# Second attention of an AdaLN/MoE block: the sixteen slot products added by accumulating TensorE transposes, without folds on GpSimd and VectorE

## The chip, the cores and the metric

The kernel runs on one core of one Trainium2 chip. The metric is the device time of one execution in microseconds (us), the median of three runs.

## The reference

Two layers over x of 8 sequences x 128 tokens x 128 features. Layer 0 is a modulated linear map, an attention over tokens with 16 heads, and a mixture of eight experts of which the router keeps two. Layer 1 is the one that matters here: a modulated projection, an attention over the 16 heads inside each token, an output projection, and another mixture of experts. Cut to the second attention:

```python
kx = modulated_linear(x, s, k_aff_w, k_aff_b, k_w, k_b).reshape(B, N, 16, 8)
q = k = v = kx
scores = einsum('bnhd,bnjd->bnhj', q, k) / sqrt(8)
A = softmax(scores, axis=-1)
out = einsum('bnhj,bnjd->bnhd', A, v).reshape(B, N, 128)
out = modulated_linear(out, s, o_aff_w, o_aff_b, o_w, o_b)
```

then `logits`, softmax, top 2 of 8 and `x + sum_e comb_e * (gelu(xf @ w1_e) @ w2_e)`. All is float32.

## The kernel before

It is one program with a hand-written instruction stream for each engine; semaphores named in the code set what waits for what, and each engine goes through its own stream in order. The layers' experts run as 16 jobs each (8 experts, 2 halves of 512 tokens) in which TensorE multiplies, ScalarE applies GELU, VectorE splits and weighs, GpSimd splits weights and accumulates.

The second attention lies between the two expert layers. Tokens of one sequence b (128 of them) sit on the partitions, and the sixteen heads with eight numbers each lie along the row. For each cyclic distance s ("slot") between a head and its partner, the row of values shifted by s is multiplied with the weights of that slot; the sum of the sixteen products is the attention's output. VectorE makes the 9 near slots (`near_values`, L1008), GpSimd the 7 far ones (L1106), both into `prod` (the tile `probs` of the rows, two buffers by the parity of b). Of sequences 2q and 2q+1 the scores, the maxima and the exponentials are made together (`head_products` L963, `near_scores` L970, `maxima` L976, `less_maximum` L983, exponential on ScalarE, `exponentials_sum` L989, `inverse` L994, `weights` L999 and L1000), interleaved on VectorE with the near products of the pair before.

TensorE adds the slots and transposes at once: each slot's 128x128 block is the stationary operand, the identity the moving one, and the products accumulate in one bank (L256 is the helper `mm`; in the rows these are `bank<-const,probs`). Ahead of that some slots are folded on other engines: GpSimd adds far slots 12 to 14 onto 9 to 11 for every b (L1113), and VectorE adds near slots 5 to 8 onto 1 to 4 for b of 5, 6 and 7 (`fold`, L1017). So TensorE adds 13 blocks for b of 0 to 4 and 9 for the last three. Then ScalarE reads the bank with a scale (`att_read`), TensorE multiplies with the output weights (`output`, `bank<-early,const`), ScalarE adds the bias (`mo`), and TensorE makes the router's `logits` (`bank<-const,mo`), each one or two sequences behind. A buffer of `prod` is written anew only after `att_mm` of the sequence two before. After the last logits TensorE goes on with the experts of layer 1 (three chunks of three products, four products of zeros as filling, `keep_warm`, then the second products, which need the split GELU result `g_lo`).

Of the kernel before, what the change touches and what calls it, by code (L numbers as in the profile page):

```python
# [6 lines left out]
BATCH, SEQ, D = 8, 128, 128  # L7
# [49 lines left out]
ROUTE_AFTER = (5, 8)  # L57
WMOD_AFTER = (20, 24)
MAX_AFTER = 1
NEAR_SLOTS = list(range(NEAR))  # L60
FAR_LEFT = list(range(NEAR, NEAR + 3)) + list(range(NEAR + 6, H1))
START_FILL = (1, 4)
FOLDED = BATCH - 3
LAG = 2


def program(nc, cond_pack, proj_pack, x_t, const_pack, sel_pack, w_layer0, w_layer1, out):
    with ExitStack() as ctx:
# [3 lines left out]
        def sem(name):  # L72
            return ctx.enter_context(nc.semaphore(name))
# [89 lines left out]
        def u_copy(blk, n):  # L163
# [25 lines left out]
            sem("w_done"), sem("h_mm"), sem("gelu_done"), sem("lo_done"), sem("y_mm"))  # L189
        cb_mm, cb_read, weighted_done, acc_done, x1_done = (  # L190
            sem("cb_mm"), sem("cb_read"), sem("weighted_done"), sem("acc_done"), sem("x1_done"))
        kx_dup, far_sum, near_sum = sem("kx_dup"), sem("far_sum"), sem("near_sum")
        kx_mm, sub_done, soft_exp, a_done, prod_near, prod_far = (
            sem("kx_mm"), sem("sub_done"), sem("soft_exp"), sem("a_done"), sem("prod_near"), sem("prod_far"))
        near_done, doubled, far_done = sem("near_done"), sem("doubled"), sem("far_done")
# [58 lines left out]
        def _(pe):  # L254
            def mm(dst, lhs, rhs, start=True, stop=True, **kw):
                return nc.tensor.matmul(dst, lhs, rhs, start=start, stop=stop, **kw)  # L256
# [278 lines left out]
            for b in range(BATCH):  # L535

                if b >= 2:
                    pe.wait_ge(att_read, b - 1)
                pe.wait_ge(far_sum, b + 1)
                near = NEAR_SLOTS if b < FOLDED else NEAR_SLOTS[:5]  # L540
                for s in FAR_LEFT + near:
                    if s == near[0]:
                        pe.wait_ge(*((prod_near, b + 1) if b < FOLDED else (near_sum, b - FOLDED + 1)))
                    m = mm(bank[3 + b % 2][:, 0:128], prod[:, b % 2, 128 * s:128 * (s + 1)], C("ident"),
                           start=s == FAR_LEFT[0], stop=s == near[-1])
                m.then_inc(att_mm, 1)
                if b >= 1:
                    output(b - 1)
                if b >= 2:
                    logits(1, b - 2)  # L550
# [175 lines left out]
        def _(dve):  # L726
# [282 lines left out]
                                view(near_weights[:, b % 2, :, :], 0, [[H1, NEAR], [1, H1], [0, D1]]),  # L1009
                                view(kx2[:, b, :], 0, [[D1, NEAR], [D1, H1], [1, D1]]), ALU.mult).then_inc(prod_near, 1)  # L1010

            def fold(b):

                if b >= FOLDED:
                    dve.wait_ge(prod_near, b + 1)
                    first, second = (prod[:, b % 2, 128 * n:128 * (n + 4)] for n in (1, 5))
                    v.tensor_tensor(first, first, second, ALU.add).then_inc(near_sum, 1)  # L1017


            s = head_products(0)  # L1020
            near_scores(0, s)
            s = maxima(0)
# [1 line left out]
            for q in range(BATCH // 2 - 1):  # L1024
                s = head_products(q + 1)
                w = exponentials_sum(q)
                near_scores(q + 1, s)
                w = inverse(q, w)
                w = weights(q, w)
                near_values(2 * q, w)  # L1030
                s = maxima(q + 1)
                fold(2 * q)
                near_values(2 * q + 1, w)
                less_maximum(q + 1, s)
                fold(2 * q + 1)
            q = BATCH // 2 - 1
            w = exponentials_sum(q)
            w = inverse(q, w)
            w = weights(q, w)
            for b in (2 * q, 2 * q + 1):  # L1040
                near_values(b, w)
                fold(b)
            split_output(1, 0)
            routing(1)
            experts(1)
# [2 lines left out]
        @block.gpsimd  # L1048
        def _(pool):
            p = nc.gpsimd  # L1050


            p.memset(val[:], 0.0).then_inc(val_zero, 1)
            pool.wait_ge(val_zero, 1)
            p.memset(view(val[:], 16, [[512, BATCH], [129, GROUPS], [32, 4]]), 1.0).then_inc(val_clear, 1)

            def split_weights(k):

                if k >= 2 * E:
                    return  # L1060
                width = 2 * CHUNKS[k // E] * 128
                pool.wait_ge(ld_w[k % 2], 16 * (k // 2 + 1))
                if slot_free(k) is not None:
                    pool.wait_ge(y_mm, END_CHUNK[slot_free(k) * HALVES + HALVES - 1])
                at = slice(weight_slot(k), weight_slot(k) + width)
                p.tensor_copy(w_hi[:, at], raw[:, k % 2, 0:width]).then_inc(pool_chain, 1)
                pool.wait_ge(pool_chain, k + 1)
                p.tensor_tensor(w_lo[:, at], raw[:, k % 2, 0:width], w_hi[:, at].bitcast(F32),  # L1068
                                ALU.subtract).then_inc(w_done, 1)

            def accumulate(j):
                layer, _, half = JOBS[j]
                tokens = slice(half * HALF, (half + 1) * HALF)
                pool.wait_ge(weighted_done, j + 1)
                before = xhs if j < HALVES else x1
                if j >= 1:
                    pool.wait_ge(acc_done, accumulated(j) - 1)
                p.tensor_tensor(x1[:, tokens], before[:, tokens], weighted[:, j % 2, :], ALU.add).then_inc(acc_done, 1)  # L1078

            def layer_of_experts(layer):  # L1080
                for e in range(E):
                    k = layer * E + e

                    if layer == 0 and e in (1, 2, 4):
                        split_weights({1: 6, 2: 7, 4: 8}[e])
                    elif layer == 1:
                        split_weights(k + 2)
                    for half in range(HALVES):
                        if by_gpsimd(k * HALVES + half):
                            accumulate(k * HALVES + half)  # L1090

            for k in range(6):
                split_weights(k)
                if k == 0:
                    pool.wait_ge(ld_const, 32)
                    for w, name in enumerate(("wk_t", "wo_t")):
                        p.tensor_tensor(wsq[:, w, :], C(name), C(name), ALU.mult).then_inc(wsq_done, 1)
            layer_of_experts(0)
            split_weights(E + 1)
            for b in range(BATCH):  # L1100
                i = b % 2
                pool.wait_ge(a_done, b // 2 + 1)
                if b >= 2:
                    pool.wait_ge(att_mm, b - 1)

                p.tensor_tensor(prod[:, i, NEAR * 128:].rearrange("p (s h d) -> p s h d", s=H1 - NEAR, h=H1),  # L1106
                                view(amat[:, b // 2 % 2, b % 2, :, :], H1 * NEAR, [[H1, H1 - NEAR], [1, H1], [0, D1]]),
                                view(kx2[:, b, :], D1 * (H1 - 1), [[-D1, H1 - NEAR], [D1, H1], [1, D1]]),
                                ALU.mult).then_inc(prod_far, 1)

                pool.wait_ge(prod_far, b + 1)
                first, second = (prod[:, i, 128 * n:128 * (n + 3)] for n in (NEAR, NEAR + 3))
                p.tensor_tensor(first, first, second, ALU.add).then_inc(far_sum, 1)  # L1113
            pool.wait_ge(kx_mm, HALVES)
            layer_of_experts(1)

# [84 lines left out]
```

## Time and profile before

| what | value |
|---|---|
| median of 3 runs | 335.48 us (333.29 to 336.73) |
| profiled execution | 336.82 us, its span 334.9 us |
| busy share of the span | TensorE 83%, VectorE 68%, ScalarE 50%, GpSimd 32% |
| mean granted TensorE clock | 0.806 |
| second attention, in the span | about 172 to 227 us |

The profiled execution's own time has 1.9 us around its span. The granted clock is given as a share of full speed: 1.00 is 2.4 GHz, 0.50 is 1.2 GHz. An idle time in brackets names the engine that ended it. A float32 product leaves two records per matmul (184 records for the 5 x 13 + 3 x 9 = 92 blocks), a transpose leaves one.

### The profile page before, as it was taken

The numbers are of one execution on the slowest core, as the hardware profiler recorded it, in microseconds if no ns is written. First come the engines' busy times: TensorE is split into PE (matmuls) and PEld (weight loads), VectorE is DVE, ScalarE is ACT, GpSimd is POOL, SyncE is SP. The second block draws the span as 40 slices with busy tenths as digits, with TensorE's granted clock in tenths as the row PEclk, the third lists the DMA queues.
The fourth block names the chain that finished last, engine by engine and source line by source line (L and its number), as shares of the span: only waits on it lengthen the run. The fifth ranks groups of instructions, "written<-read, shape, count | busy, mean of one in ns | idle before, by whom it ended". The sixth has DMA issues, their size and how long they took to land.

```text
span 334.9 us, 4517 instructions
## 1 busy us (share of the span) xinstructions
PE 278.5 (83%) x1593; PEld 205.4 (61%) x1593; DVE 228.1 (68%) x382; ACT 167.5 (50%) x335; POOL 106.2 (32%) x84
## 2 busy tenths in 40 slices
PE   6859599888888889999950379688999999999993
PEld 1446466655665557677630369685767777777771
DVE  2199645555634877767798999987676657566664
ACT  1036344444433846777614122227657776776771
POOL 4283000000000056373520633791063652553110
PEclk9655555555556979999995587799999999999997
DMA  7633000000000002120020000002002201000001
GB/s 170 215 95 93 3 0 3 2 0 2 2 0 2 0 0 75 52 65 0 1 65 0 0 1 0 2 0 65 0 1 63 66 0 63 0 2 0 1 2 64
DMA packets 3158, 9.82 MB, mean 29 GB/s; under 512 B 366, under 2 KB 366, under 8 KB 3070
## 3 DMA queue, kind: packets, MB, share of 16 engines
q1 hardware_dynamic: 3134, 9.52, 9.8%
q8 instruction: 13, 0.21, 0.3%
q14 instruction: 11, 0.08, 0.1%
HBM read 8.99 MB, written 0.52 MB: 28 GB/s over the span
## 4 chain that ended last, share of the span: by engine, by line
PE 66%; DVE 18%; ACT 5%; issue 4%; POOL 3%; DMA 3%; ACTq 0%; DVEq 0%; POOLq 0%
PE bank L256 65%; DVE negm L825 5%; DMA early<-in_cond_pack 3%; DVE early L963 2%; DVE val L970 2%; POOL probs L1106 2%; POOL probs L1113 1%; DVE g_lo L925 1%; ACT L560 1%; ACT val L560 1%; DVE cbs L934 1%; ACT probs L560 1%; ACT g_hi L560 1%; DVE bank L989 1%; ACT bank L560 1%
## 5 line engine op out<-in xcount | busy, mean ns | idle before, releaser
L925 DVE TENSOR_TENSOR g_lo<-bank,g_hi 128x512 fp32r<-128x512 f32 x96 | 66.2, 691 | 42.7 <-ACT bank L560 41.5
L1078 POOL TENSOR_TENSOR x<-x,weighted 128x512 f32<-128x512 f32 x26 | 33.6, 1293 | 78.9 <-DVE weighted L912 58.8
L560 ACT ACTIVATE g_hi<-bank 128x512 fp32r<-128x512 f32 x64 | 38.3, 599 | 28.9 <-PE bank L256 28.9
L256 PE MATMUL bank<-const,probs 128*128 128x128 f32 x184 | 27.7, 320 | 22.8 <-POOL probs L1113 22.8
L256 PE MATMUL bank<-g_hi,w_hi 128*128 128x512 f32 x96 | 41.7, 434 | 4.2 <-DVE g_lo L925 3.8
L256 PEld LDWEIGHTS bank<-const,probs 128*128 128x128 f32 x184 | 26.6, 233 | 23.3 <-POOL probs L1113 16.4
L256 PE MATMUL bank<-mo_hi,w_hi 128*128 128x512 f32 x96 | 38.5, 401 | 0.4 <-DVE mo_lo L803 0.4
L560 ACT ACTIVATE bank<-bank 128x512 f32<-128x512 f32 x64 | 38.0, 594 | 0.0
L256 PE MATMUL bank<-g_hi,w_lo 128*128 128x512 f32 x96 | 37.7, 393 | 0.0
L256 PE MATMUL bank<-mo_hi,w_lo 128*128 128x512 f32 x96 | 37.7, 393 | 0.0
L256 PE MATMUL bank<-mo_lo,w_hi 128*128 128x512 f32 x96 | 37.6, 392 | 0.0
L256 PE MATMUL bank<-g_lo,w_hi 128*128 128x512 f32 x96 | 37.6, 392 | 0.0
L825 DVE TENSOR_REDUCE negm<-bank 128x4 f16<-128x512 f32 x32 | 19.9, 690 | 20.0 <-PE bank L256 20.0
L1078 POOL TENSOR_TENSOR x<-xhs,weighted 128x512 f32<-128x512 f32 x2 | 2.6, 1276 | 91.7 <-DVE weighted L909 91.7
L1068 POOL TENSOR_TENSOR w_lo<-raw,w_hi 128x512 fp32r<-128x512 f32 (+1 forms) x16 | 29.8, 1860 | 1.3
L560 ACT ACTIVATE g_hi<-bank,const 128x512 fp32r<-128x512 f32 x32 | 22.2, 693 | 14.8 <-PE bank L256 13.4
L256 PEld LDWEIGHTS bank<-g_hi,w_hi 128*128 128x128 f32 x96 | 18.2, 190 | 16.7 <-issue 9.4
L560 ACT ACTIVATE hi<-bank 128x512 f16<-128x512 f32 x16 | 9.4, 597 | 36.9 <-PE bank L256 35.6
L1106 POOL TENSOR_TENSOR probs<-val 128x896 f32<-128x896 f32 x8 | 14.0, 1747 | 30.3 <-DVE val L999 28.5
L560 ACT ACTIVATE probs<-bank 128x512 f32<-128x512 f32 x33 | 17.2, 616 | 11.6 <-PE bank L256 11.6
L934 DVE TENSOR_SCALAR cbs<-bank 128x512 f32<-128x512 f32 x32 | 21.8, 682 | 1.3 <-PE bank L256 1.3
L560 ACT ACTIVATE bank<-bank,const 128x512 f32<-128x512 f32 x32 | 21.1, 660 | 0.0
(138 smaller groups left out, 484.9 us busy)
## 6 DMA issues: line engine op xcount, KB each, us to landing
raw<-in_w_layer SPq DMA_DIRECT2D x8, 512.0 KB, 3.6
raw<-in_w_layer SPq DMA_DIRECT2D x8, 256.0 KB, 2.8
early<-in_cond_pack SPq DMA_DIRECT2D x1, 1145.6 KB
xT<-in_x_t SPq DMA_DIRECT2D x1, 512.0 KB, 10.6
out_t<-x SPq DMA_DIRECT2D x2, 256.0 KB, 2.6
const<-in_const_pack SPq DMA_DIRECT2D x1, 469.0 KB, 11.2
projp<-in_proj_pack SPq DMA_DIRECT2D x1, 449.5 KB, 9.8
selp<-in_sel_pack SPq DMA_DIRECT2D x1, 64.0 KB, 11.2
```

What stands on the lines that cost most here:

```text
L256: return nc.tensor.matmul(dst, lhs, rhs, start=start, stop=stop, **kw)
L560: return nc.scalar.activation(dst, src, func, **kw)
L825: v.tensor_reduce(negm[:, b % 2, :, 32 * r + 16:32 * r + 17], bank[3 + r][:].rearrange("p (g t) -> p g t", g=GROUPS), AX.X, ALU.max, negat ...
L925: v.tensor_tensor(g_lo[:, c % 3, :], bank[1 + c % 3][:], g_hi[:, c % 3, :].bitcast(F32), ALU.subtract).then_inc(lo_done, 1)
L934: v.tensor_scalar(cbs[:, j % 2, :], bank[5 + j % 2][:], scale, None, ALU.mult).then_inc(cb_read, 1)
L963: return mark(v.tensor_tensor(dots.rearrange("p (t s c) -> p t s c", t=2, s=NEAR), view(bank[1 + q // 2], 256 * (q % 2), [[128, 2], [0, NE ...
L970: v.tensor_reduce(gram[:, :, 0:NEAR, 0:H1], dots.rearrange("p (t s h d) -> p t s h d", t=2, s=NEAR, h=H1), AX.X, ALU.add).then_inc(near_do ...
L989: return mark(v.tensor_reduce(total, amat[:, q % 2, :, :, :].rearrange("p t s h -> p t h s"), AX.X, ALU.add))
L1068: p.tensor_tensor(w_lo[:, at], raw[:, k % 2, 0:width], w_hi[:, at].bitcast(F32), ALU.subtract).then_inc(w_done, 1)
L1078: p.tensor_tensor(x1[:, tokens], before[:, tokens], weighted[:, j % 2, :], ALU.add).then_inc(acc_done, 1)
L1106: p.tensor_tensor(prod[:, i, NEAR * 128:].rearrange("p (s h d) -> p s h d", s=H1 - NEAR, h=H1), view(amat[:, b // 2 % 2, b % 2, :, :], H1 ...
L1113: p.tensor_tensor(first, first, second, ALU.add).then_inc(far_sum, 1)
```

## The change

The folds on both engines, and their semaphores `far_sum` and `near_sum`, are gone. TensorE adds all sixteen slots itself, near ones first, then the far ones, each by a matmul in transpose mode (`is_transpose=True`) that accumulates in the same bank. Nothing is put in to fill TensorE's time: the stage has, as before, no products of zeros.

```diff
@@ -57,10 +57,7 @@
 ROUTE_AFTER = (5, 8)
 WMOD_AFTER = (20, 24)
 MAX_AFTER = 1
-NEAR_SLOTS = list(range(NEAR))
-FAR_LEFT = list(range(NEAR, NEAR + 3)) + list(range(NEAR + 6, H1))
 START_FILL = (1, 4)
-FOLDED = BATCH - 3
 LAG = 2
 
 
@@ -189,7 +186,7 @@
             sem("w_done"), sem("h_mm"), sem("gelu_done"), sem("lo_done"), sem("y_mm"))
         cb_mm, cb_read, weighted_done, acc_done, x1_done = (
             sem("cb_mm"), sem("cb_read"), sem("weighted_done"), sem("acc_done"), sem("x1_done"))
-        kx_dup, far_sum, near_sum = sem("kx_dup"), sem("far_sum"), sem("near_sum")
+        kx_dup = sem("kx_dup")
         kx_mm, sub_done, soft_exp, a_done, prod_near, prod_far = (
             sem("kx_mm"), sem("sub_done"), sem("soft_exp"), sem("a_done"), sem("prod_near"), sem("prod_far"))
         near_done, doubled, far_done = sem("near_done"), sem("doubled"), sem("far_done")
@@ -536,13 +533,13 @@
 
                 if b >= 2:
                     pe.wait_ge(att_read, b - 1)
-                pe.wait_ge(far_sum, b + 1)
-                near = NEAR_SLOTS if b < FOLDED else NEAR_SLOTS[:5]
-                for s in FAR_LEFT + near:
-                    if s == near[0]:
-                        pe.wait_ge(*((prod_near, b + 1) if b < FOLDED else (near_sum, b - FOLDED + 1)))
-                    m = mm(bank[3 + b % 2][:, 0:128], prod[:, b % 2, 128 * s:128 * (s + 1)], C("ident"),
-                           start=s == FAR_LEFT[0], stop=s == near[-1])
+                for n in range(H1):
+                    if n == 0:
+                        pe.wait_ge(prod_near, b + 1)
+                    elif n == NEAR:
+                        pe.wait_ge(prod_far, b + 1)
+                    m = mm(bank[3 + b % 2][:, 0:128], prod[:, b % 2, 128 * n:128 * (n + 1)], C("ident"),
+                           start=n == 0, stop=n == H1 - 1, is_transpose=True)
                 m.then_inc(att_mm, 1)
                 if b >= 1:
                     output(b - 1)
@@ -1009,14 +1006,6 @@
                                 view(near_weights[:, b % 2, :, :], 0, [[H1, NEAR], [1, H1], [0, D1]]),
                                 view(kx2[:, b, :], 0, [[D1, NEAR], [D1, H1], [1, D1]]), ALU.mult).then_inc(prod_near, 1)
 
-            def fold(b):
-
-                if b >= FOLDED:
-                    dve.wait_ge(prod_near, b + 1)
-                    first, second = (prod[:, b % 2, 128 * n:128 * (n + 4)] for n in (1, 5))
-                    v.tensor_tensor(first, first, second, ALU.add).then_inc(near_sum, 1)
-
-
             s = head_products(0)
             near_scores(0, s)
             s = maxima(0)
@@ -1029,17 +1018,14 @@
                 w = weights(q, w)
                 near_values(2 * q, w)
                 s = maxima(q + 1)
-                fold(2 * q)
                 near_values(2 * q + 1, w)
                 less_maximum(q + 1, s)
-                fold(2 * q + 1)
             q = BATCH // 2 - 1
             w = exponentials_sum(q)
             w = inverse(q, w)
             w = weights(q, w)
             for b in (2 * q, 2 * q + 1):
                 near_values(b, w)
-                fold(b)
             split_output(1, 0)
             routing(1)
             experts(1)
@@ -1107,10 +1093,6 @@
                                 view(amat[:, b // 2 % 2, b % 2, :, :], H1 * NEAR, [[H1, H1 - NEAR], [1, H1], [0, D1]]),
                                 view(kx2[:, b, :], D1 * (H1 - 1), [[-D1, H1 - NEAR], [D1, H1], [1, D1]]),
                                 ALU.mult).then_inc(prod_far, 1)
-
-                pool.wait_ge(prod_far, b + 1)
-                first, second = (prod[:, i, 128 * n:128 * (n + 3)] for n in (NEAR, NEAR + 3))
-                p.tensor_tensor(first, first, second, ALU.add).then_inc(far_sum, 1)
             pool.wait_ge(kx_mm, HALVES)
             layer_of_experts(1)
```

TensorE, where sequences 6 and 7 of the second attention are added (`bank3` takes 6, `bank4` takes 5 and 7; `bank5` and `bank6` are the output projection's). Before, from the logits ahead of the output of 4 on:

```order
L256 MATMUL bank6<-early,const 128x128 [waits mo_done,att_read]
L256 MATMUL bank7<-const,mo 128x8 [waits mo_done]
L256 MATMUL bank4<-const,probs 128x128 [waits far_sum,att_read]
L256 MATMUL bank4<-const,probs 128x128 x3
L256 MATMUL bank4<-const,probs 128x128 [waits near_sum]
L256 MATMUL bank4<-const,probs 128x128 x4
L256 MATMUL bank5<-early,const 128x128 [waits mo_done,att_read]
L256 MATMUL bank7<-const,mo 128x8 [waits mo_done]
L256 MATMUL bank3<-const,probs 128x128 [waits far_sum,att_read]
```

After, the same place:

```order
L253 MATMUL bank6<-early,const 128x128 [waits mo_done,att_read]
L253 MATMUL bank7<-const,mo 128x8 [waits mo_done]
L253 MATMUL bank4<-const,probs 128x128 [waits prod_near,att_read]
L253 MATMUL bank4<-const,probs 128x128 x8
L253 MATMUL bank4<-const,probs 128x128 [waits prod_far]
L253 MATMUL bank4<-const,probs 128x128 x6
L253 MATMUL bank5<-early,const 128x128 [waits mo_done,att_read]
L253 MATMUL bank7<-const,mo 128x8 [waits mo_done]
L253 MATMUL bank3<-const,probs 128x128 [waits prod_near,att_read]
```

The wait on a folded sum ahead of the first block became a wait on the near product; nine blocks in a row depend on it, and seven on the far product.

VectorE, end of the second attention (L983 is `less_maximum` of the last pair, L802 the split for the experts). Before:

```order
L983 TENSOR_TENSOR val<-val,bank0 128x512 [waits prod_far,dve_chain]
L1017 TENSOR_TENSOR probs<-probs 128x512 [waits prod_near]
L989 TENSOR_REDUCE bank0<-val 128x32 [waits soft_exp]
L994 RECIPROCAL bank0<-bank0 128x32 [waits dve_chain]
L999 TENSOR_TENSOR val<-val,bank0 128x2x112 [waits dve_chain]
L1000 TENSOR_TENSOR bank0<-val,bank0 128x288
L1008 TENSOR_TENSOR probs<-bank0,val 128x1152 [waits att_mm,dve_chain]
L1017 TENSOR_TENSOR probs<-probs 128x512 [waits prod_near]
L1008 TENSOR_TENSOR probs<-bank0,val 128x1152 [waits att_mm,dve_chain]
L1017 TENSOR_TENSOR probs<-probs 128x512 [waits prod_near]
L802 CAST mo_hi<-mo 128x512 [waits mo_done]
L803 TENSOR_TENSOR mo_lo<-mo,mo_hi 128x512 [waits dve_chain]
```

After (the numbers of the lines are three lower):

```order
L980 TENSOR_TENSOR val<-val,bank0 128x512 [waits prod_far,dve_chain]
L986 TENSOR_REDUCE bank0<-val 128x32 [waits soft_exp]
L991 RECIPROCAL bank0<-bank0 128x32 [waits dve_chain]
L996 TENSOR_TENSOR val<-val,bank0 128x2x112 [waits dve_chain]
L997 TENSOR_TENSOR bank0<-val,bank0 128x288
L1005 TENSOR_TENSOR probs<-bank0,val 128x1152 [waits att_mm,dve_chain] x2
L799 CAST mo_hi<-mo 128x512 [waits mo_done]
L800 TENSOR_TENSOR mo_lo<-mo,mo_hi 128x512 [waits dve_chain]
```

The three folds are gone, and the near products of 6 and 7 follow each other directly.

GpSimd, last three sequences and the first weight split of layer 1. Before:

```order
L1106 TENSOR_TENSOR probs<-val 128x896 [waits att_mm,a_done]
L1113 TENSOR_TENSOR probs<-probs 128x384 [waits prod_far]
L1106 TENSOR_TENSOR probs<-val 128x896 [waits att_mm,a_done]
L1113 TENSOR_TENSOR probs<-probs 128x384 [waits prod_far]
L1106 TENSOR_TENSOR probs<-val 128x896 [waits att_mm,a_done]
L1113 TENSOR_TENSOR probs<-probs 128x384 [waits prod_far]
L1066 CAST w_hi<-raw 128x1024 [waits y_mm,ld_w_even,kx_mm]
L1068 TENSOR_TENSOR w_lo<-raw,w_hi 128x1024 [waits pool_chain]
```

After, with the split ahead of the stage as well:

```order
L1052 CAST w_hi<-raw 128x1024 [waits y_mm,ld_w_odd]
L1054 TENSOR_TENSOR w_lo<-raw,w_hi 128x1024 [waits pool_chain]
L1092 TENSOR_TENSOR probs<-val 128x896 [waits a_done] x2
L1092 TENSOR_TENSOR probs<-val 128x896 [waits att_mm,a_done] x6
L1052 CAST w_hi<-raw 128x1024 [waits y_mm,ld_w_even,kx_mm]
L1054 TENSOR_TENSOR w_lo<-raw,w_hi 128x1024 [waits pool_chain]
```

Eight far products now stand in a row, each held by its weights and the buffer alone.

## Rows read from the trace of the kernel before

**Rows 1.** Stretches, TensorE alone: length, busy (records), granted clock, DMA share, GB/s.

```profile
15.30:17.30 2.00, 1.97 (x9) 0.50 0.00 0
60.00:95.00 35.00, 30.53 (x344) 0.50 0.01 1
190.00:194.50 4.50, 4.50 (x23) 0.50 0.00 0
195.00:198.00 3.00, 3.00 (x30) 1.00 0.00 0
...
212.20:215.00 2.80, 2.80 (x13) 0.50 0.00 0
215.30:227.30 12.00, 10.44 (x89) 1.00 0.00 1
```

**Rows 2.** Chain of waits that ended last, 208 to 232 us: start, length, what.

```profile
212.18 4.61 PE bank L256 x26
...
220.03 1.75 POOL probs L1106
...
221.86 1.32 POOL probs L1113
...
223.32 2.26 PE bank L256 x18
...
227.49 0.24 DVE rt L862
...
231.84 0.47 PE bank L256
```

**Rows 3.** VectorE in order of time: start, length, line and operation, idle before.

```profile
209.53 1.36 DVE L1008 TENSOR_TENSOR probs<-bank,val 128x1152 f32<-128x1152 f32 x1
...
213.60 0.69 DVE L1017 TENSOR_TENSOR probs<-probs 128x512 f32<-128x512 f32 x1
214.37 1.03 DVE L989 TENSOR_REDUCE bank<-val 128x32 f32<-128x512 f32 x1
...
216.14 0.46 DVE L1000 TENSOR_TENSOR bank<-val,bank 128x288 f32<-128x288 f32 x1
216.88 1.36 DVE L1008 TENSOR_TENSOR probs<-bank,val 128x1152 f32<-128x1152 f32 x1 [0.29 <-PE bank L256]
...
219.33 1.36 DVE L1008 TENSOR_TENSOR probs<-bank,val 128x1152 f32<-128x1152 f32 x1
```

**Rows 4.** All engines in order of time: a far product, the last exponential.

```profile
209.21 1.75 POOL L1106 TENSOR_TENSOR probs<-val 128x896 f32<-128x896 f32 x1 [5.75 <-DVE val L999]
...
213.71 0.63 ACT L560 ACTIVATE val<-val 128x512 f32<-128x512 f32 x1 [3.32 <-DVE val L983]
```

**Rows 5.** Layer 0's transposes by tile: ns min/median/max, first and last start.

```profile
L285 PE MATMUL bank<-projp,probs x8: 421/421/421, 15.4 to 16.8; 128*128 128x128 f32 x8
```

**Rows 6.** TensorE in order of time, single matmuls and route transposes at both clocks.

```profile
104.41 0.63 PE L256 MATMUL bank<-early,const 128*128 128x128 f32 x2
...
105.69 0.43 PE L256 MATMUL bank<-const,mo 128*128 128x8 f32 x2
...
115.81 1.04 PE L433 MATMUL bank<-const,parts 128*16 128x128 f32 x8
...
121.01 0.63 PE L256 MATMUL bank<-g_hi,w_lo 128*128 128x512 f32 x1
121.44 0.63 PE L256 MATMUL bank<-mo_hi,w_hi 128*128 128x512 f32 x1
```

**Rows 7.** TensorE in order of time: the thirteen blocks of sequence 3.

```profile
205.78 3.15 PE L256 MATMUL bank<-const,probs 128*128 128x128 f32 x26
```

**Rows 8.** TensorE in order of time: start of layer 1's experts.

```profile
227.31 0.47 PE L256 MATMUL bank<-mo_hi,w_hi 128*128 128x512 f32 x1
...
229.48 1.04 PE L256 MATMUL bank<-zeros 128*128 128x512 f16 x4
231.84 0.47 PE L256 MATMUL bank<-g_hi,w_hi 128*128 128x512 f32 x1 [1.32 <-DVE g_lo L925]
```

## Prediction

> **What bounds the kernel now.** I read the granted clock first. It is 0.806 in the mean, and the stretches say where the second attention stands [rows 1]: when a pair of sequences comes, TensorE starts at 0.50, and at 215.3 to 227.3 us it has 1.00. Then I followed the chain of waits through the end of the stage [rows 2]. Up to the weights of the last pair it is VectorE's work without a gap. From 212.18 us on it is TensorE's thirteen blocks of sequence 4 (4.61 us), then GpSimd: the far product of 7 at 220.03, its fold at 221.86 (1.32 us), the nine blocks of 7 at 223.32 (2.26 us), the output projection and the logits, and the routing that begins at 227.49. The experts' second product comes at 231.84. So there are two places where the change can move the end: what holds sequences 6 and 7 back after the last weights, and what TensorE's clock is from there on.
>
> **VectorE's folds.** Three. The first, of 0.69 us, costs nothing now: it ends at 214.29 [rows 3], while the next step, the sum at 214.37, needs ScalarE's exponential, 213.71 + 0.63 = 214.34 [rows 4]. Taking it away gives 0; the exponential is late next. The second stands between the near products of 6 and 7, in the 1.1 us from 218.24 to 219.33; the third follows at 220.7 and is done before GpSimd's last fold. Without them the near product of 6 can start when its weights are there, 216.14 + 0.46 = 216.6 instead of 216.88 [rows 3], and ends at 217.96; that of 7 ends at 219.35, if its buffer is free.
>
> **GpSimd's folds.** Eight; the last one is 1.32 us on the chain [rows 2]. The chain also has the far product of 7 queued behind the fold of 6. Without folds the far products of 6 and 7 follow the weights (216.2) at once, 2 x 1.75 us: about 218.1 and 219.9 instead of 223.2 for the folded one. For sequence 4 the far product ends at 209.21 + 1.75 = 210.96 [rows 4], its near product at 210.89 [rows 3], so TensorE can start 1.2 us before its 212.18 [rows 2]. GpSimd's next work, a weight split, comes earlier; nothing waits for it.
>
> **TensorE's blocks, at either clock.** It adds 16 instead of 13 or 9. What one costs is read from transposes of the same shape in layer 0: eight starts from 15.4 to 16.8 us, each lasting 421 ns [rows 5]. Seven steps in about 1.5 us are 0.214 us each, at a clock of 0.50 [rows 1]. At 1.00 the route transposes, with a smaller stationary block, take 1.04 us for eight including the tail [rows 6], so not over 0.13; half the cold pace is 0.107, and I take 0.11. The ends for a warm one are 0.11 and 0.24, the price of a product, 3.15 us for thirteen [rows 7]. I stay at the low end, since the loads of two records per product fit into that 0.24, so one load fits into 0.12. Output projection and logits cost 0.42 and 0.43 at 0.50 (of 0.63 and 0.43 [rows 6], 0.2 of the first is its tail), and half at 1.00. So a sequence costs TensorE 16 x 0.214 + 0.85 = 4.27 us cold and 16 x 0.11 + 0.44 = 2.2 us warm. Before, a late one cost 9 x 0.23 + 0.44 = 2.5 us warm. The change is a loss of 1.8 us per sequence at one clock and a gain of 0.3 at the other: the clock decides.
>
> **Which clock.** The trace shows that a busy TensorE alone does not raise it: between 60 and 95 us it is busy 30.53 of 35 us, with small and narrow products, at 0.50 throughout [rows 1]. What raised it in this stage were float32 products of 128x128 without a gap: busy all of 190 to 194.5 us and 212.2 to 215 us at 0.50, then 1.00 [rows 1]. After the change these products are gone. Between the transposes there is one real product of 0.42 us and a logit of eight columns per sequence. Of transposes alone the trace has 8 in a row, at 0.50 [rows 1, 5], which is too short to say; the eight at 115.81 us [rows 6] ran at a clock that products around them had raised. I take it that transposes, like the narrow products of layer 0, do not raise it, and let the other case be the first rival. The nearest rows for it are those of 60 to 95 us; against it speaks only that the transposes are full in their shape.
>
> The Trainium skill, "TensorE: Matmul & The Clock Gate", Part 4: PE-mode transpose, states that in transpose mode the full clock does not engage, because a transpose does not count as a busy TensorE in the same way. By it the sum is the cold one below; if it is wrong here, the sum is the first rival's. No stretch of this trace is long enough to show it. The same section puts a transpose in a kernel at about 275 ns; 16 of them would be an estimate of 4.4 us per sequence instead of 3.4, and the starts of rows 5 speak against it.
>
> **The sum, cold.** Sequence 4 starts at 210.95. 5 starts 4.27 later, at 215.2, and ends at 215.2 + 3.4 + 0.2 (tail) = 218.85. Only then are the buffers for 7 free: near product to 220.2, far to 220.6. TensorE is later still: 6 starts at 219.5, 7 at 223.8, and its last block is done at 227.4, against 223.32 + 2.26 = 225.58 now: +1.8. The products and the waits that follow take 1.91 us to 227.49 now; cold they take 0.16 more. So routing begins at about 229.5: +2.0. The path from there to the first second product (VectorE, ScalarE with its table, GELU, split) has no TensorE in it and keeps its length: 233.85. But TensorE now has to do its nine first products and four of zeros cold. They fill 227.31 to about 230.3 today, and TensorE idles 1.32 us after them [rows 8]. Cold one costs 0.43 [rows 6], 13 x 0.43 = 5.6, from 229.35 to 234.95: 1.1 us too late. All of them are full products without a gap, so I expect the clock up somewhere in them or soon after; if it is up 4.5 us in, they are 0.5 late, if only after 6 or 7 us, 1.1 plus half of the time beyond. I take 1.1. After that the experts bind on TensorE as before, and a delay is passed on whole. Sum: 2.0 + 1.1 = +3.1 us. Its ends are +2.0 (the clock comes early) and +4.4 (late, and some waits of 0.1 between sequences). The profiled execution has 336.82, so 339.9 for it; from the median of 335.5, which is 1.3 lower, **338.6 us**. Its own range is 337.5 to 340.0.
>
> **Rivals.**
> First, transposes count like products. Then sequence 4 is cold (TensorE idled ahead of it), the clock is up by about 215.2 as it is now, 5 is done by 217.2, the near product of 6 ends at 217.96, 6 starts at 218.0, 7 at 218.0 + 2.2 = 220.2 (its far product is there at 219.9) and is done at 222.2: 3.4 us before 225.58. All after it moves along, at 1.00. That is 332.1 us from the median. For it: at 0.50 these runs of 3.4 us are as dense as products. Against it: rows 1, as said. It decides from a clock of 1.00 at 218 to 222 us. 0.30.
> Second, they count, but the clock comes one or two sequences late: 5 cold and 6 warm gives 7 done at 223.6, -2.0; 6 cold too gives 0 or so. About 334.5 us. 0.10.
> Third, the change does not save what it means to: an accumulating transpose costs what the product did, 0.24 warm. Then 4 lasts 4.61 + 3 x 0.24 = 5.3 us from 210.95, and 5, 6 and 7 take 3.8 + 0.44 each: 7 is done at about 229.3, +3.7 us, 339.2 us, with a good clock. The single record of a transpose [rows 5] against the two of a product [rows 7] speaks against it. 0.06.
> The rest, 0.54, is the forecast but for 0.02 for something larger.
>
> **How the numbers follow.** One per cent, 3.4 us, is about what a measurement of this kernel tells from no change. Of the forecast's 0.52 a little less than half lies beyond +3.4 (0.22), the rest within 1% (0.30). Of the first rival's 0.30 half lies beyond -3.4 (0.15). The second counts within (0.10), the third is slower (0.06), as is the rest (0.02). So faster 0.15, same 0.55, slower 0.30. Most of the chance is on both sides of zero, so the range has to reach from the first rival, 332.1 less 0.4, to 340.5, beyond the late clock: 331.7 to 340.5.
>
> **What would show it.** In the profile after: sixteen transposes per sequence, single records; VectorE's order of time without L1017, and the sum for the last pair where it was, at 214.3 or 0.1 to 0.2 earlier. The clock at 0.50 in every stretch from 189 to 229 us, a sequence's transposes 3.4 us long, the first experts' products at 0.43 apart, TensorE the chain's owner from 211 us on: that is the forecast. A clock of 1.00 by 215 to 218 us and 1.8 us per sequence is the first rival. I would be wrong in the size, not the mechanism, if the clock rises much sooner or later in the experts than 5 us in.

## The result: 330.3 us, 4.8 us faster

| | before | after |
|---|---|---|
| median | 335.12 us (6 runs) | 330.30 us (327.91 to 332.21, 6 runs) |
| ratio | | 0.9855 (0.9819 to 0.989) |
| profiled execution, span | 336.82, 334.9 us | 331.06, 328.9 us |
| mean granted clock | 0.806 | 0.810 |

Two further sets gave 0.9828 (0.9799 to 0.9856) and 0.9857 (0.9813 to 0.9902). For the first of them I had expected 0.990, with all of the gain inside the stage; that missed, and its rival, a saving outside the stage as well, held. The three give 5.1 us in the mean: faster in each set, by more than 1%, but not surely by 2%. Ratios here and below leave out runs more than 1.5% above the fastest of the same kernel (two of ten with VectorE's folds back, one of ten with ordinary products), medians take in all runs.

The first view is TensorE in stretches of the changed kernel (length, busy and records, granted clock, DMA share, GB/s), as [rows 1] were of before.

```profile
187.00:189.90 2.90, 2.82 (x13) 0.50 0.00 0
190.10:192.00 1.90, 1.90 (x20) 1.00 0.01 4
197.00:203.30 6.30, 5.02 (x24) 0.50 0.00 1
...
211.00:213.40 2.40, 2.40 (x13) 0.50 0.00 0
214.00:222.00 8.00, 6.66 (x59) 1.00 0.01 2
222.00:227.00 5.00, 3.52 (x16) 1.00 0.37 105
```

Next the same engine in order of time, the sixteen blocks of sequences 0 and 1 together (32 records), of 2, 5, 6 and 7; compare [rows 7] and the 2.26 us of nine blocks in [rows 2].

```profile
187.08 5.13 PE L253 MATMUL bank<-const,probs 128*128 128x128 f32 x32 [15.11 <-DVE probs L1005]
...
198.28 3.65 PE L253 MATMUL bank<-const,probs 128*128 128x128 f32 x16 [5.85 <-DVE probs L1005]
...
212.54 2.61 PE L253 MATMUL bank<-const,probs 128*128 128x128 f32 x16
...
216.55 1.94 PE L253 MATMUL bank<-const,probs 128*128 128x128 f32 x16 [1.05 <-DVE probs L1005]
...
218.69 1.94 PE L253 MATMUL bank<-const,probs 128*128 128x128 f32 x16
```

From 187.08 us on TensorE had done nothing but transposes, after 15 idle us, and at 190.1 us the clock was at 1.00. It did not stay there: sequence 2 ran at 0.50 after 5.85 idle us, and from 211 us on the end of sequence 4 did, after 4.1 idle us ahead of that sequence. From 214 us on it is at 1.00, through sequences 6 and 7 and into the experts. A sequence's sixteen blocks take 3.65 us at 0.50 and 1.94 at 1.00, tails included: the 0.214 and 0.11 us per transpose of the prediction.

VectorE at the end of the stage, to be held against [rows 3]:

```profile
211.40 0.68 DVE L980 TENSOR_TENSOR val<-val,bank 128x512 f32<-128x512 f32 x1
212.78 1.04 DVE L986 TENSOR_REDUCE bank<-val 128x32 f32<-128x512 f32 x1 [0.70 <-ACT val L557]
...
215.04 2.62 DVE L1005 TENSOR_TENSOR probs<-bank,val 128x1152 f32<-128x1152 f32 x2
```

The sum for the last pair (212.78) still follows its difference by 1.38 us, as at 213.00 and 214.37 before: the first fold was free. The near products of 6 and 7 now run as one piece of 2.62 us from 215.04.

The chain of waits of the same stretch (start, length, what), against [rows 2]:

```profile
212.11 0.64 ACT val L557
...
216.41 1.76 POOL probs L1092
...
219.43 2.69 POOL w_lo L1054
222.12 0.40 PE bank L253 x2
...
222.55 0.23 DVE rt L859
```

GpSimd's far product of 7 is there at 218.17 (216.41 + 1.76), TensorE goes over from sequence 6 to the blocks of 7 at 218.69, and routing begins at 222.55. One step of this chain is not to be believed: it has the last logits at 222.12 released by GpSimd's weight split `w_lo`. Those logits wait for `mo_done` alone, which ScalarE gives at 221.61 + 0.46 = 222.07:

```profile
221.61 0.46 ACT L557 ACTIVATE mo<-bank,const,demod 128x128 f32<-128x128 f32 x1 [0.23 <-PE bank L253]
```

The split merely ended at the same moment. Where a chain goes through an engine that the code does not wait for, the code decides.

**Where the time went.** I split each profile at two instructions: VectorE's first head products, and its first read of the logits (`rt`).

| profile | stage begins | routing begins | stage | reported time less VectorE's last end |
|---|---|---|---|---|
| before, three profiles | 172.32, 172.35, 169.98 | 227.49, 227.99, 225.44 | 55.17, 55.64, 55.46 | 5.50, 5.40, 5.41 |
| after, first two profiles | 170.90, 168.90 | 222.55, 220.56 | 51.65, 51.66 | 4.65, 4.64 |

A third profile of the change has a stage of 51.66 too. So the stage gives 55.42 - 51.66 = 3.8 us (3.5 in the two profiles the prediction compares), and something behind the last computing instruction gives 0.8. Between routing and VectorE's last instruction both kernels take 103.83 and 103.86 us.

### The profile page after: what moved, and what is told of

Read it like the earlier page. It is cut to its first block, busy times and chain, and to the rows that moved or that the text cites. A ratio compares the mean times of both kernels' runs of the same rounds, so it can differ in the third digit from the quotient of the medians.

```text
span 328.9 us, 4394 instructions
## 1 busy us (share of the span) xinstructions
PE 269.9 (82%) x1537; PEld 196.9 (60%) x1537; DVE 224.4 (68%) x379; ACT 167.6 (51%) x335; POOL 97.3 (30%) x76
## 4 chain that ended last, share of the span: by engine, by line
PE 60%; DVE 25%; ACT 5%; issue 5%; DMA 3%; POOL 2%; ACTq 0%; DVEq 0%; POOLq 0%
PE bank L253 59%; DVE negm L822 5%; DVE early L960 3%; DVE val L967 3%; DMA early<-in_cond_pack 3%; DVE kop L781 1%; DVE bank L973 1%; DVE probs L1005 1%; DVE bank L986 1%; DVE g_lo L922 1%; ACT hi L557 1%; POOL w_lo L1054 1%; ACT L557 1%; DVE val L980 1%; ACT val L557 1%
## 5 line engine op out<-in xcount | busy, mean ns | idle before, releaser
L253 PE MATMUL bank<-const,probs 128*128 128x128 f32 x128 | 20.4, 329 | 26.1 <-DVE probs L1005 26.1
L253 PEld LDWEIGHTS bank<-const,probs 128*128 128x128 f32 x128 | 19.1, 178 | 26.6 <-DVE probs L1005 15.3
```

## The experiments

**Transposes with all the folds.** One part of the change alone:

```diff
-                           start=s == FAR_LEFT[0], stop=s == near[-1])
+                           start=s == FAR_LEFT[0], stop=s == near[-1], is_transpose=True)
```

> The kernel before with all its folds, its blocks added by accumulating transposes (13 or 9 per sequence). Path theory (the folds of GpSimd and VectorE stood ahead of the last blocks, and transposes keep the clock up): only part of the gain, since sequence 7 still waits for GpSimd's fold, which ends about 0.7 us earlier, and its nine blocks take 1.0 instead of 2.1 us: -1.7 us against before. Rival, the cheaper blocks on TensorE are the whole gain and the folds cost nothing: -3.5 to -5 us, as for the change. Second rival, the clock stays at 1.2 GHz when transposes are few: 0 or slower.

Measured 334.26 us, ratio 0.9981 (0.9946 to 1.0017). The stretches and TensorE's order of time in it:

```profile
214.00:217.00 3.00, 1.51 (x14) 1.00 0.00 0
218.00:224.00 6.00, 5.62 (x27) 0.50 0.00 0
224.00:230.00 6.00, 5.75 (x16) 0.50 0.30 90
```

```profile
213.98 1.18 PE L256 MATMUL bank<-const,probs 128*128 128x128 f32 x9
...
218.08 2.15 PE L256 MATMUL bank<-const,probs 128*128 128x128 f32 x9 [2.57 <-POOL probs L1113]
...
221.18 2.15 PE L256 MATMUL bank<-const,probs 128*128 128x128 f32 x9 [0.30 <-POOL probs L1113]
```

With nine transposes per sequence the clock fell in the 2.57 idle us behind sequence 5 and stayed at 0.50 into the experts. Nine blocks at 0.50 take 2.15 us, as long as nine products did at 1.00 (2.26, [rows 2]); the stage is 54.87 us. From routing to the experts' first second product it takes 5.17 us instead of 4.35. The mean clock of its ten runs, 0.786 to 0.801, lies at or below that of all six of the change (0.801 to 0.825), so the profiled run is hardly alone in it. These are the consequences that I had forecast for the change itself, and their price in the experts is 0.8 us where I had 1.1. What would have brought the clock back stays open: TensorE was busy 5.62 of 6 us and then 5.75 of 6 at 0.50, while 2.9 us of transposes sufficed in the change at 187 us. The ratio is that of the second rival of the expectation; the first expectation had the waits right and the clock wrong.

**The same, with TensorE kept at work by transposes.**

```diff
+                if b >= 6:
+                    for _ in range({6: 16, 7: 7}[b]):
+                        nc.tensor.transpose(bank[1][:, 0:128], C("wk"), C("ident"))
                 pe.wait_ge(far_sum, b + 1)
```

> The kernel with all folds and transposes, and 16 transposes of a constant into a free bank ahead of sequence 6 and 7 ahead of sequence 7, where TensorE waited for GpSimd. Nothing of the result is changed. Theory (it is how densely TensorE is kept at work, transposes counting, that holds the clock): 1.00 from 214 us to the experts; nine blocks 1.2 us instead of the 2.15 of that kernel at 0.50, the experts' start 0.8 us shorter; stage 53.7 instead of 54.9 us. Rival (transposes of themselves don't hold it; some other product did in the change): 0.50 again after the blocks of 5, and no gain or a loss.

```profile
215.90:223.00 7.10, 5.76 (x52) 1.00 0.01 2
223.00:230.00 7.00, 5.29 (x30) 1.00 0.26 75
```

```profile
216.90 1.95 PE L541 MATMUL bank<-const 128*128 128x128 f32 x16
219.44 1.20 PE L256 MATMUL bank<-const,probs 128*128 128x128 f32 x9 [0.60 <-POOL probs L1116]
```

The clock held at 1.00 from 215.9 to 230 us, nine blocks took 1.20 us, the stage 53.33 us, routing to second product 4.47 us. The total is 334.11 us, 0.9955 (0.9922 to 0.9989). Its ten runs lie at 331.8 to 333.4 us (five of them, mean clock 0.797 to 0.816) and at 334.8 to 335.1 (0.793 to 0.808). The profiled run, 334.98 us, is of the second group and yet the clock held in its stage; what parts the groups is not shown. What it shows is the cause: transposes that compute nothing keep TensorE's clock where the waits let it fall.

It also splits the gain of the stage. At a clock of 1.00 and with all folds the stage takes 53.33 us, 2.1 less than before; without the folds, in the change, 51.66, another 1.7 less. With transposes, all folds and the clock down it takes 54.87. The filling is worth 2.2 us in the two profiles (1.5 in the stage, 0.7 on the way to the second product) but only 0.9 between the two ratios, whose intervals overlap, so its size in the total is not settled.

**Ordinary products, sixteen of them.**

```diff
-                           start=n == 0, stop=n == H1 - 1, is_transpose=True)
+                           start=n == 0, stop=n == H1 - 1)
```

> The change with ordinary float32 products in place of the transposes: sixteen per sequence, no folds. Path theory: TensorE becomes the bound, 3.8 us warm for sixteen and 0.44 for what follows, sequence 7 done some 3.7 us later than before: +3 to +4 us. Rival, the removed folds are the gain whatever TensorE does: -2 us or more.

Measured 335.78 us, 1.0007 (0.9965 to 1.005). Sequences 5 and 6 (7 follows in the same way at 221.84):

```profile
213.80 3.82 PE L253 MATMUL bank<-const,probs 128*128 128x128 f32 x32
...
217.82 3.82 PE L253 MATMUL bank<-const,probs 128*128 128x128 f32 x32
```

TensorE is the bound, 4.02 us from sequence to sequence, as expected (3.8 + 0.44, less what overlaps). The stage is 56.31 us, 0.9 more than before, not 3 to 4: the products held the clock at 1.00 from 191 us on, so sequence 4 ran warm (3.81 us for sixteen) and, without GpSimd's fold ahead of it, started 1.3 us earlier in the stage, which I had not counted. Without the folds but with products the gain is gone, so the two parts of the change need each other.

**VectorE's folds back.** The function `fold` and its calls as before, twelve transposes for sequences 5 to 7, all sixteen ahead of them.

> The change, but VectorE still folds four near slots for sequences 5, 6 and 7; GpSimd folds nothing. Path theory: the near product of 7 waits for the fold of 6, its own fold follows, TensorE starts sequence 7 at about 221.2 us of the old trace and adds twelve blocks: -2.9 us against before, 0.5 us short of the change's 3.4. Rival, VectorE's folds carry half of the gain or more: -1.5 us or less.

Measured 335.84 us, 1.0001 (0.9953 to 1.0049), but in runs far apart: 332.2 to 333.5 us at a mean clock of 0.811 to 0.821, and 334.7 to 338.7 at 0.785 to 0.806. The profiled run is one of the three shorter ones, and yet:

```profile
216.00:218.00 2.00, 2.00 (x11) 0.50 0.00 0
219.00:226.00 7.00, 6.00 (x35) 1.00 0.27 77
```

```profile
210.37 2.24 PE L254 MATMUL bank<-const,probs 128*128 128x128 f32 x12
...
215.65 2.79 PE L254 MATMUL bank<-const,probs 128*128 128x128 f32 x12 [2.69 <-DVE probs L1015]
...
219.53 1.50 PE L254 MATMUL bank<-const,probs 128*128 128x128 f32 x12 [0.55 <-DVE probs L1015]
```

Twelve blocks take 2.24, 2.79 and 1.50 us as the clock goes. TensorE is idle 2.69 us ahead of sequence 6, for the fold, and the clock is down when its blocks start. The stage is 55.25 us, 3.6 more than the change's. But the clock is not what costs these 3.6 us here. It is up again by 219 us, and TensorE then idles 0.55 us until VectorE's fold of 7 is done. The path to the blocks of 7 goes through VectorE alone: near product of 6, its fold, near product of 7, its fold. The three folds, and what GpSimd did beside them:

```profile
208.81 0.68 DVE L1015 TENSOR_TENSOR probs<-probs 128x512 f32<-128x512 f32 x1
...
213.23 2.28 DVE L1015 TENSOR_TENSOR probs<-probs 128x512 f32<-128x512 f32 x1
...
216.81 2.58 DVE L1015 TENSOR_TENSOR probs<-probs 128x512 f32<-128x512 f32 x1
```

```profile
211.50 3.45 POOL L1103 TENSOR_TENSOR probs<-val 128x896 f32<-128x896 f32 x2 [3.65 <-DVE val L997]
...
216.48 2.35 POOL L1065 TENSOR_TENSOR w_lo<-raw,w_hi 128x1024 fp32r<-128x1024 f32 x1
```

With GpSimd idle the fold takes 0.68 us. The other two end at 215.51 and 219.39 us, each 0.56 us after GpSimd's instruction (214.95, 218.83), as if they could only run once it was over: 1.60 and 1.90 us too long, 3.5 together. The near products, one operand of which is in a bank, keep their 1.34 to 1.36 us beside the same GpSimd work. In the kernel before, the folds took 0.69, 0.94 and 1.59 us, the last two ending 0.54 us after GpSimd's products; there GpSimd's products and folds lay at other moments. My expectation of -2.9 had the path right and the length of the folds wrong. In the seven longer runs, at a mean clock of 0.785 to 0.806, the clock may cost as well; none of them is profiled.

**GpSimd's folds back.** Its fold and `far_sum` as before, 13 transposes, near ones first; VectorE folds nothing.

> The change, but GpSimd folds its three far slots for every sequence as before; VectorE folds nothing; TensorE transposes 13 blocks, near ones first. Path theory: the folded far slots of 7 are ready at 222.4 us of the old trace instead of 223.2, and only four transposes follow them: -2.5 us in the stage, 52.7 instead of 55.2. Last wait 1.7 us if it goes with VectorE's folds, 2.8 if with any fold. Rival for the clock: 13 transposes leave it at 0.50 in more places, and the stage is 54 us or more.

Measured 332.33 us, 0.9904 (0.9871 to 0.9938), -3.2 us. Stage 52.11 us, so 3.3 of 3.8 us remain with this fold in, more than the 2.5 expected: sequence 7's nine near blocks are added (1.18 us) while GpSimd is still at its far product and fold. In the profiled run more is lost behind the stage. From routing to VectorE's last instruction it takes 106.05 us instead of 103.9. VectorE, GpSimd and TensorE there:

```profile
220.21 0.84 DVE L861 TENSOR_TENSOR rt<-rt,rs 128x64 f32<-128x64 f32 x1
```

```profile
218.60 2.38 POOL L1054 TENSOR_TENSOR w_lo<-raw,w_hi 128x1024 fp32r<-128x1024 f32 x1
```

```profile
226.00:228.00 2.00, 2.00 (x6) 0.50 0.00 0
```

The third step of the routing takes 0.84 us instead of 0.22, and ends 0.07 us after GpSimd's weight split (220.98), which the fold had made late; in the change the split ends at 222.11, before routing begins. So the second product comes 4.98 us after routing instead of 4.36. TensorE idles 1.98 us ahead of it instead of 1.35, and from 225.5 to 228.5 us its products run at 0.43 us each, the pace of 0.50, which is most of the other 1.6 us. Whether the other nine runs lose the same is not shown; their ratio is 0.5% above the change's, 1.6 us.

**Every transpose twice** (the sum is doubled, so the output is another).

> The change with every transpose issued twice (the sum is doubled, so the output is another): 32 per sequence. Path theory: at 0.11 us each TensorE is the bound from sequence 4 on, 3.5 us for the blocks and 0.44 for what follows, the clock up in all of 5 to 7: +5 to +6 us against the change, about +1 against before. Rival, TensorE has room left behind the other engines: less than +1 us against the change. If transposes do not hold the clock, 6.8 us per sequence: +15 us or more.

Measured 335.77 us, 1.0032 (1.0 to 1.0063), +5.5 us against the change's first median. Stage 58.63 us, 7.0 over the change's. Sequences 4 and 5 (32 records each; 6 and 7 as 5):

```profile
209.08 6.45 PE L253 MATMUL bank<-const,probs 128*128 128x128 f32 x32 [3.22 <-DVE probs L1006]
...
215.73 3.69 PE L253 MATMUL bank<-const,probs 128*128 128x128 f32 x32
```

Warm, 32 transposes take 3.69 us: 0.11 each again. The first theory holds; TensorE's spare time in the change is less than these 1.8 us per sequence.

**Filling in layer 0.** Six products of zeros stand at the end of the first attention. One kernel leaves them out, one has twelve transposes in their place:

```diff
-            keep_warm(4, bank[3])
+            transposes(8)
             output_projection(BATCH - 1)
-            keep_warm(2, bank[3])
+            transposes(4)
```

> The change without the six products of zeros at the end of layer 0's attention (about 102.7 to 105.9 us of the old trace, where the clock rises to 1.00 with the first expert products). Theory: with nothing in their place the clock is still 0.50 when the experts begin, and rises in them, 2 to 5 us in. A control for the next run.

> The change with twelve transposes of a 128x128 float32 constant, 0.21 us each at 0.50, in place of those six products of zeros, 0.43 us each. Theory (transposes count as products do): the clock rises where it does with the zeros, about at the first expert product. Rival (transposes count less): it rises later, as without filling.

Without filling (the experts begin at 104.28):

```profile
104.40:106.90 2.50, 2.50 (x7) 0.50 0.03 7
107.00:107.90 0.90, 0.90 (x4) 0.50 0.00 0
109.00:111.00 2.00, 2.00 (x9) 1.00 0.00 0
```

With transposes (the experts begin at 103.39):

```profile
100.10:103.30 3.20, 3.20 (x17) 0.50 0.00 0
103.40:105.40 2.00, 2.00 (x6) 0.50 0.03 8
106.00:108.00 2.00, 0.96 (x5) 1.00 0.00 0
```

The clock was up 3.8 us after the first expert product without filling, 2.2 us after it with transposes, 0.2 us after it with zeros in the change (104.7 against 104.49). Single runs, 331.0 and 328.45 us, whose clocks in layer 0 differ anyway. It points the same way, but one run of each does not settle how much a transpose is worth beside a product.

**The last wait.** In all profiles of before, SyncE's queue waits longer for the stored output than in those of the change. The waits of the queue in a second profile of before, and in the change:

```profile
SPq L68 <- DMA out_t<-x: 2.8, 1, 2.8
```

```profile
SPq L65 <- DMA out_t<-x: 1.7, 1, 1.7
```

> The change with the two removed semaphores declared again and used by nothing. In the kernels with VectorE's folds the queue's last wait for the stored output is 2.8 to 2.9 us, without them 1.7. Theory: it is the count of semaphores, or where they lie, and the wait is 2.8 us again. Rival: it is something in the instruction streams, and it stays at 1.7.

It stayed at 1.7 us: not the semaphores. Then three one-column memsets of VectorE that nothing reads:

> The change with three one-column memsets of VectorE, one per pair, which nothing reads. Theory (the length of VectorE's instruction stream sets the late wait at the end): last wait 2.8 us, total +0.8 us against the change. Rival: 1.7 us, and no difference but 0.2 us for the three.

```profile
SPq L65 <- DMA out_t<-x: 2.8, 1, 2.8
```

The wait is back at 2.8 us. The DMA queues' table has one more packet in the queue that carries instructions, the change first, then the padded kernel:

```profile
q14 instruction: 9, 0.07, 0.1%
```

```profile
q14 instruction: 10, 0.08, 0.1%
```

Over all profiles the two go together: ten packets or eleven and 2.8 to 2.9 us in the kernels with VectorE's folds or with the memsets, nine and 1.7 us in those without. So 0.8 us of the gain (1.1 in the wait, 0.3 given back outside the span) goes with three instructions fewer in VectorE's stream, folds or memsets alike. How they delay that wait is not shown. The padded kernel's four runs have a median of 331.99 us, 0.9874 (0.9814 to 0.9934), too few to weigh the 0.8 in the total.

**The kernel before, profiled again.**

> The kernel before, profiled once more. Theory: the stage (first head products to routing) is not always 55.2 us; where TensorE's clock comes later, its 13 products per sequence at 0.50 make it 56 or more, and that is the part of the measured gain over 3.5 + 0.8 us. Rival: 55.2 again, and a last wait of 2.8 us.

> The kernel before, profiled a third time. Theory: where the stage begins (172.3 us in two profiles) is the run's, by where the clock rises in layer 0, and a third profile can show 169 to 171. Rival: 172.3 again, and the kernel before is late ahead of the stage each time. Stage 55.2 to 55.7, last wait 2.8 us.

The stage took 55.64 and 55.46 us, and in the third profile it began at 169.98. So where it begins differs between executions of one and the same kernel.

**Two moves on top.** The output projection of 5 and the logits of 4, ahead of the blocks of 6 instead of behind them:

```diff
+                if b == BATCH - 2:
+                    output(b - 1)
+                    logits(1, b - 2)
                 if b >= 2:
                     pe.wait_ge(att_read, b - 1)
```

> The change with only the first of the two moves: output projection of 5 and logits of 4 ahead of the blocks of 6. Theory: stage 0.35 us shorter than the change's 51.65. Rival: 0, the far product of 7 being late next.

```profile
216.41 3.69 PE L253 MATMUL bank<-const,probs 128*128 128x128 f32 x32 [0.23 <-DVE probs L1008]
```

Sequences 6 and 7 run as one piece, the stage is 51.28 us, 0.37 shorter. With the near product of 5 moved behind the last difference as well:

> The change and two moves. Output projection of 5 and logits of 4 come ahead of the blocks of sequence 6, where TensorE idles 1.05 us, instead of between those of 6 and 7 (0.37 us on the chain). And VectorE makes the near product of 5 after the difference from the last maxima, in the 0.7 us in which it waits for the last exponential. Theory: both are on the path, the stage 1.0 us shorter than the change's (51.65 to about 50.6), if the clock stays up. Rival: sequence 5's blocks now end later than the last weights and 6 waits for them, or the clock falls in the longer idle time: no gain.

Measured 329.91 us, 0.9857 (0.9828 to 0.9887). Stage 51.97 us: the rival. VectorE's last weights came 0.6 us earlier, but sequences 4 and 5 ran at 0.50 for the most part, and 6 now stands behind the output projection of 5: its blocks started 46.4 us after the stage's begin instead of 45.65. For the single move once more, with the changed kernel beside it:

> The changed kernel a third time. Theory: stage 51.7 us, last wait 1.7 us, so -3.75 and -0.8 against the mean of three profiles of before: -4.5 us, ratio 0.9865; the two earlier ratios, 0.9855 and 0.9828, scatter around it by where the clock rises in layer 0.

> The change with output projection of 5 and logits of 4 ahead of the blocks of 6. Theory: stage 51.3 us, -0.4 us against the change in the total, about what the runs' spread can hide. Rival: no difference.

329.85 us (0.9857) for the change and 330.64 us (0.9864, 0.9826 to 0.9902) for the move. In this profile its stage is 51.58 us, where I had expected 51.3. No version was found that beats the change by what these runs can tell.

## Why the prediction was wrong

It said 338.6 us, range 331.7 to 340.5; measured 330.3. The step that failed is "I take it that transposes, like the narrow products of layer 0, do not raise it". They do: with nothing but transposes for 2.9 us the clock rose; the eight of [rows 5] were too few to show it. The row that I had taken as nearest, 35 us at 0.50 in [rows 1] with TensorE busy for 30.53 of them, is of products of few rows and columns. The transposes' own shape, full 128x128, was nearer, and the text had named it as the one thing that spoke against those rows. The Trainium skill's sentence in "TensorE: Matmul & The Clock Gate", Part 4: PE-mode transpose, that the full clock does not engage for transposes, does not agree with this kernel: 1.00 at 190.1 to 192 us with transposes alone ahead of it. The cold sum followed from this step; its +3.1 us did not come.

- VectorE's folds: the first free, right. The second and third off the chain, right in the change. What they would cost if kept (`fold` back: the stage 3.6 us longer) was in no step: 3.5 us of it are two folds that last 2.28 and 2.58 us beside GpSimd's work instead of 0.68.
- GpSimd's folds on the chain: right, and partly replaceable. With them back the stage is 0.45 us longer, and in the profiled run 2.2 us more are lost behind it.
- Price of a transpose, 0.214 cold and 0.11 warm: right at both clocks. The Trainium skill's 275 ns in the same section, which it gives for bf16 transposes, is close to what one record lasts at 1.00 (272 to 273 ns). But transposes overlap and follow each other in 0.11 us, so the prediction's estimate of 4.4 us per sequence took a duration for a pace.
- The first rival: 4 cold, the clock up by about 215, 7 done 3.4 us earlier, 332.1 us. The mechanism is this, to the place: clock 1.00 from 214 us, 6 at 216.55, 7 at 218.69, done at 220.63, in a trace whose stage begins 1.42 us earlier (only 4 was in part still warm). The stage is 3.5 us shorter in the pair of profiles compared. I gave it 0.30 and should have given it more than half.
- Its time was 1.8 us too high, and so the range missed. 0.8 us lies behind the last computing instruction, in a wait that no step had. 0.4 us is that the kernel before had 335.12 us over six runs and not 335.48, and 0.3 us that its profile had its shortest stage of three. The last 0.3 us are not traced. Of the 5.1 us over three sets, 0.5 to 0.6 are found in no stretch; it is no more than the spread of the stage's begin, 167.6 to 172.3 us over all profiles, and stays open.
- The cold mechanism was not wrong as such. A stage and an experts' start at 0.50 is what happened with nine transposes per sequence instead of sixteen, at 0.8 us in the experts.

## What to carry to other kernels

Ask of every removed or thinned piece of TensorE work what it did to the granted clock, and of every wait that stands ahead of TensorE how long it lets TensorE idle: nine transposes per sequence, with all folds, lost the clock and with it 2.2 us in the profiles. Ask of every small VectorE instruction what GpSimd does beside it: here two folds of 0.68 us grew to 2.3 and 2.6 us and undid nearly the whole gain of the stage. The trace of before had already shown them at 0.94 and 1.59 us instead of 0.69. So read an instruction's length again wherever another engine's work moves beside it, also where the instruction is the old one. Full-size accumulating transposes are worth trying in place of float32 products with an identity: half the time, and they can raise and hold the clock. How densely they must come these runs do not settle. And when a rule and the shape of the work point to different sides, a range has to hold the whole of the other case, its unexplained part included.

## What the runs showed of the hardware

- A float32 transpose of 128x128 that accumulates in a bank costs 0.11 us at 1.00 and 0.21 at 0.50; a product with the identity 0.23 at 1.00 (3.15 us for thirteen).
- Transposes alone took the clock from 0.50 to 1.00 within 2.9 us (187.1 to 190.1 us). It fell in pauses, also between sequences of sixteen. At the end of the stage it fell with nine of them per sequence, and stayed up with sixteen, or with nine and some idle ones. Twelve us of nearly full TensorE work at 0.50, transposes first and products then, did not bring it back until 231 us in the kernel with all folds.
- A VectorE addition of 128x512 with both operands in `probs` took 0.68 us alone and up to 2.58 us beside GpSimd, ending 0.54 to 0.56 us after GpSimd's instruction; near products with one operand in a bank kept 1.36 us.
- Three memsets of one column lengthened the last wait for the output from 1.7 to 2.8 us, along with one more instruction packet.
